# Routed experts on slots of 128 gathered rows, in place of all experts on all tokens

**Profile.** How to read it: one execution, slowest core, us unless ns; L and a number is a source line. 1 busy time by engine, 2 the same in 40 slices (tenths; PEclk the granted TensorE clock), 3 DMA queues, 4 the chain that set the end, 5 groups by cost and what they waited for, 6 DMA issues and landing times. The chain is left out here.

```text
span 1340.5 us, 24240 instructions
## 1 busy us (share of the span) xinstructions
PE 1277.8 (95%) x8340; PEld 1142.1 (85%) x8340; DVE 1021.7 (76%) x2073; ACT 854.8 (64%) x2166; POOL 900.7 (67%) x724
## 2 busy tenths in 40 slices
PE   6699999999999999999999999999999699999997
PEld 5589899889989888989889989988888578888886
DVE  3898988889888998898989898888987555333233
ACT  5677767676867786778677776767666355323232
POOL 1687777787878777887778777778787145424332
PEclk9899999999999999999999999999999899999999
DMA  5000000000001000000000000000002100000000
GB/s 176 1 16 17 9 17 1 25 2 17 1 25 33 17 1 24 1 17 17 9 1 17 17 9 17 1 17 1 9 1 111 59 1 0 17 0 17 1 17 16
DMA packets 19897, 25.38 MB, mean 19 GB/s; under 512 B 3504, under 2 KB 16048, under 8 KB 19392
## 3 DMA queue, kind: packets, MB, share of 16 engines
q1 hardware_dynamic: 19776, 23.83, 5.5%
HBM read 21.73 MB, written 2.10 MB: 18 GB/s over the span
## 5 line engine op out<-in xcount | busy, mean ns | idle before, releaser
L916 POOL TENSOR_TENSOR probs<-probs,row_rec 128x128 f32<-128x128 f32 (+7 forms) x256 | 321.9, 1265 | 77.2 <-DVE row_rec L843 74.5
L921 POOL TENSOR_TENSOR pt_l<-pt_full,pt_h 128x512 fp32r<-128x512 f32 (+3 forms) x256 | 266.0, 1048 | 124.2 <-ACT pt_h L715 123.6
L704 ACT ACTIVATE probs<-s_bank,row_negmax 128x128 f32<-128x128 f32 (+7 forms) x256 | 189.5, 741 | 50.4 <-DVE row_negmax L838 49.5
L838 DVE CUSTOM_DVE_ANT_0 s_bank<-s_bank,causal 128x128 f32<-128x128 f32 (+7 forms) x256 | 192.3, 759 | 26.9 <-PE s_bank L549 26.7
L561 PE MATMUL ring<-ident,probs 128*128 128x128 f32 x1152 | 175.7, 274 | 3.0 <-DVE q_tl L748 0.7
L715 ACT ACTIVATE pt_h<-pt_full 128x512 fp32r<-128x512 f32 (+3 forms) x256 | 118.5, 469 | 80.7 <-DVE pt_full L780 75.4
L780 DVE TENSOR_TENSOR pt_full<-ring,tri 128x512 f32<-128x512 f32 (+3 forms) x256 | 121.7, 484 | 44.7 <-PE ring L568 44.2
L561 PEld LDWEIGHTS ring<-ident,probs 128*128 128x128 f32 x1152 | 136.3, 141 | 18.9 <-issue 3.1
L580 PE MATMUL o_bank<-pt_h,v_h 128*128 128x512 f32 (+3 forms) x384 | 146.3, 381 | 5.9 <-POOL pt_l L921 3.6
L549 PE MATMUL s_bank<-k_th,q_th 128*128 128x384 f32 (+5 forms) x384 | 144.5, 376 | 6.0 <-ACT probs L704 4.6
L1398 DVE TENSOR_TENSOR silu<-b_bank,silu 128x512 f32<-128x512 f32 x56 | 38.7, 691 | 142.5 <-PE b_bank L1128 125.5
(11 more groups left out here) (201 smaller groups left out, 3819.8 us busy)
## 6 DMA issues: line engine op xcount, KB each, us to landing
w_room<-in_L_attn_Wo_dram SPq DMA_DIRECT2D x16, 256.0 KB, 2.8
w_room<-in_L_attn_Wq_dram SPq DMA_DIRECT2D x7, 512.0 KB, 3.7
k_room<-in_xt_dram SPq DMA_DIRECT2D x8, 256.0 KB, 3.9
xs<-_attn_hidden_states_dram SPq DMA_DIRECT2D x1, 2048.0 KB, 10.7
q_room<-in_up_dram SPq DMA_DIRECT2D x1, 1792.0 KB, 6.9
k_room<-in_up_dram SPq DMA_DIRECT2D x1, 1792.0 KB, 10.7
down_raw<-in_down_dram SPq DMA_DIRECT2D x1, 1792.0 KB, 7.3
out_dram<-z SPq DMA_DIRECT2D x3, 512.0 KB, 3.1
```

The costliest lines, as they stand in the source:

```text
L704: act.activation(in_halves(probs[i], i, (i + 1) * P // 2), in_halves(s_bank[t % 2], i), ACT.Exp, scale=-1.0, bias=neg_max[:, i:i + 1], acc ...
L838: dve.tensor_tensor_reduce(scores, scores, mask, -1.0, 3e38, ALU.add, ALU.min, neg_max[:, i:i + 1]).then_inc(sems["row_max"], 1)
L916: pool.tensor_tensor(probs[i][:, :], probs[i][:, :], row_rec[:, i:i + 1].to_broadcast([P, (i + 1) * P]), ALU.mult).then_inc(sems["norm"], 1)
L921: pool.tensor_tensor(pt_l[:, n % RING, a:], pt_full[:, full_place(step), a:], pt_h[:, n % RING, a:].bitcast(F32), ALU.subtract).then_inc(s ...
```

**Timings so far.**

- median of 3 runs: 1342.06 us (1340.71 to 1342.53)
- the profiled execution: its time, and its span: 1342.31 us, 1340.5 us
- PE busy over the span: 1277.8 us (95%)
- the expert stage: 1060.0 to 1340.5 us
- routing of the first 512 tokens ends: 1079.9 us
- four transposes of 128x128 in this stage: 0.66 us
- the last matmul ends: 1332.5 us

**Reference program.**

```python
# x: (2048, 256) after attention and layer norm; E = 8, K = 2, I = 176
probs = softmax(x @ gate_w.T)
topk_p, topk_i = top_k(probs, 2)
comb = (one_hot(topk_i, 8) * topk_p[..., None]).sum(axis=1)      # (2048, 8), two entries per row
h = silu(einsum('nc,eic->eni', x, w1)) * einsum('nc,eic->eni', x, w2)
eo = einsum('eni,eci->enc', h, w3)
y = einsum('enc,ne->nc', eo, comb)
sh = silu(x @ sw1.T) * (x @ sw2.T) @ sw3.T                       # shared expert, width 352
out = layernorm(x + y + sh)
```

**Modification.** Per batch of 1024 tokens, the two choices of each token are ranked by expert on the chip (matmuls with a triangle of ones, then a chain of vector operations). Each expert gets a whole number of slots of 128 rows, 23 in all per batch. 16 indirect DMAs from POOL scatter the tokens' rows to slots in DRAM; SP loads a slot; it is transposed, split, multiplied with the expert's weights, which PE takes at an offset read into a register, transposed again, multiplied down and stored; 16 indirect DMAs fetch the two results of each token, and DVE adds them, weighted, to the shared result. The scatter buffers are filled with other rows during the attention, so that unused rows hold finite numbers. The routed weights (now whole rows of 352 columns per expert) are split by ACT, POOL and DVE; the second half of the up weights and the down weights are loaded in this stage. The shared expert stays on 4 blocks of 512.

```diff
+                if g in (1, 4):
+                    fill(sp, g // 4)
...
-NM = E * I // P
-MT = SH + NM
 NBLK = B * T // QW
-HOLD = 2
-FINISH = 2
-HALF_UP = MT // 2
-LOW_ON_DVE = 4
+HALF_I = I // 2
+SLOTS_B = (K * T + E * (P - 1)) // P
+NSLOT = B * SLOTS_B
+ROWS_B = SLOTS_B * P
+MOST = K * T // P
+XRING, YRING = 8, 4
+ROW_CONST = E + MOST + E * E + SLOTS_B
+RU_LOTS = CT * E // 2
+RD_LOTS = E // 2
+POOL_LOTS = 6
 
 
 def expert_plan():
 
 
-    def tile(i, k):
-        return [("UP", i, k)] + ([("DOWN", i, k - HOLD)] if k >= HOLD else [])
-
-    plan = [("STAT",), ("DEV",), ("LN", 0), ("UPW", 0), ("X1", 0), ("GATE",), ("UPW", 1), ("UP", 0, 0), ("LOGITS", 0), ("UPW", 2), ("BACK", 0),
-            ("ROUTE", 0, 0), ("ROUTE", 0, 1), ("ROUTE", 0, 2), ("UP", 0, 1), ("DOWNW", 0), ("LN", 1), ("UPW", 3), ("UP", 0, 2), ("COMB", 0), ("DOWN", 0, 0), ("PICK",), ("UPW", 4)]
-    beside = {3: [("DOWNW", 1), ("X1", 1), ("LN", 2), ("UPW", 5)], 4: [("LOGITS", 1), ("UPW", 6)], 5: [("BACK", 1), ("DOWNW", 2), ("X1", 2), ("UPW", 7)],
-              6: [("LOGITS", 2), ("LN", 3), ("UPW", 8)], 7: [("BACK", 2), ("DOWNW", 3), ("X1", 3), ("UPW", 9)],
-              8: [("LOGITS", 3), ("UPW", 10)], 9: [("BACK", 3), ("DOWNW", 4), ("ROUTE", 1, 0), ("UPW", 11)], 10: [("ROUTE", 1, 1), ("UPW", 12)],
-              11: [("DOWNW", 5), ("ROUTE", 1, 2), ("UPW", 13)], 12: [("DOWNW", 6)]}
-    for k in range(SH, MT):
-        plan += tile(0, k) + beside.get(k, [])
-    for i in range(1, NBLK):
-        for k in range(HOLD):
-            plan += [("UP", i, k), ("DOWN", i - 1, MT - HOLD + k)] + ([("COMB", i)] if k == 0 else [])
-        plan += [("FINISH", i - 1)]
-        for k in range(HOLD, MT):
-            plan += tile(i, k)
-    return plan + [("DOWN", NBLK - 1, MT - HOLD), ("DOWN", NBLK - 1, MT - 1), ("LAST",)]
+    def shared(i, k):
+        return [("UP", i, k)] + ([("DOWN", i, k - 1)] if k else [])
+
+    def slot(n):
+
+        first, last = n // SLOTS_B * SLOTS_B, (n // SLOTS_B + 1) * SLOTS_B - 1
+        out = []
+        if n <= last:
+            out.append(("SUP", n))
+        if n + 2 <= last:
+            out.append(("T1", n + 2))
+        if n > first:
+            out.append(("T2", n - 1))
+        if n > first + 1:
+            out.append(("SDOWN", n - 2))
+        return out
+
+    def slots(b, beside):
+        first, last = b * SLOTS_B, (b + 1) * SLOTS_B - 1
+        out = [("T1", first), ("T1", first + 1)]
+        for n in range(first, last + 1):
+            out += slot(n) + beside.get(n - first, [])
+        return out + [("T2", last), ("SDOWN", last - 1), ("SDOWN", last)]
+
+    plan = [("STAT",), ("DEV",), ("LN", 0), ("GATE",), ("X1", 0), ("LN", 1), ("X1", 1), ("LOGITS", 0), ("LOGITS", 1), ("BACK", 0), ("BACK", 1),
+            ("ROUTE", 0, 0), ("SU", 0), ("SU", 1), ("ROUTE", 0, 1), ("SU", 2), ("SD",), ("UP", 0, 0), ("ROUTE", 0, 2), ("UP", 0, 1), ("ORDER",), ("RANK", 0), ("ROUTE", 0, 3),
+            ("DOWN", 0, 0), ("SCATTER", 0), ("RU", 0), ("UP", 0, 2), ("DOWN", 0, 1), ("RU", 1), ("UP", 1, 0), ("DOWN", 0, 2), ("RU", 2), ("SHARED", 0),
+            ("RU", 3), ("UP", 1, 1), ("DOWN", 1, 0), ("RU", 4), ("RU", 5), ("UP", 1, 2), ("LN", 2), ("RU", 6), ("LN", 3), ("DOWN", 1, 1), ("RU", 7), ("DOWN", 1, 2), ("SHARED", 1),
+            ("RD", 0), ("RD", 1), ("RD", 2), ("RD", 3)]
+    plan += slots(0, {0: [("X1", 2)], 1: [("X1", 3)], 2: [("LOGITS", 2)], 3: [("LOGITS", 3), ("BACK", 2)], 4: [("BACK", 3), ("ROUTE", 1, 0)], 6: [("ROUTE", 1, 1)],
+                      8: [("ROUTE", 1, 2)], 9: [("RANK", 1)], 10: [("ROUTE", 1, 3), ("SCATTER", 1)]})
+    plan += slots(1, {0: [("GATHER", 0)], 12: [("ADD", 0, 0)], 14: [("ADD", 0, 1)], 16: [("ADD", 0, 2)], 18: [("ADD", 0, 3), ("SPREAD", 0)], 20: [("CLOSE", 0)]})
+    plan += [("GATHER", 1)]
+    for i in (2, 3):
+        for k in range(SH):
+            plan += [("UP", i, k)] + ([("DOWN", i, k - 1)] if k else [("DOWN", 2, SH - 1), ("SHARED", 2)] if i == 3 else [])
+    plan += [("DOWN", 3, SH - 1), ("SHARED", 3)]
+    for q in range(4):
+        plan += [("ADD", 1, q), ("LAST", q)]
+    return plan
...
+    if name in ("SU", "SD", "RU", "RD"):
+        return {"w_high": 1, ("w_low" if low_on_vector(step) else "w_low_pool"): 1}
...
+def low_on_vector(step):
+
+    return step in (("SU", 0), ("SU", 1)) or step[0] == "RD" or (step[0] == "RU" and step[1] >= POOL_LOTS)
...
+            def load(n):
+                b, s = divmod(n, SLOTS_B)
+                if n >= XRING:
+                    upto(sp, "turned", ("T1", n - XRING))
+                sp.dma_start(rows[:, n % XRING, :], xg[b][s * P:(s + 1) * P, :]).then_inc(rows_in[n % XRING], 16)
+
+            def store(n):
+                b, s = divmod(n, SLOTS_B)
+                upto(sp, "s_out", ("SDOWN", n))
+                sp.dma_start(yg[b][s * P:(s + 1) * P, :], y_rows[:, n % YRING, :]).then_inc(rows_out[n % YRING], 16)
+
+            upto(sp, "w_low_pool", ("RU", E // 2 - 1))
+            upto(sp, "w_high", ("RU", E // 2 - 1))
+            sp.dma_start(ru_raw[1], up_d[:, 1, :, :]).then_inc(in_ru, 16)
+            upto(sp, "w_low_pool", ("SD",))
+            upto(sp, "w_low", ("SU", 1))
+            sp.dma_start(rd_raw, down_d).then_inc(in_rd, 16)
+            for b in range(B):
+                first = b * SLOTS_B
+                sp.wait_ge(scattered[b], 16 * K * NT)
+                for n in range(first, first + XRING - 1):
+                    load(n)
+                for n in range(first, first + SLOTS_B):
+                    store(n)
+                    if n + XRING - 1 < first + SLOTS_B:
+                        load(n + XRING - 1)
+            for half in range(2):
+                sp.wait_ge(S["last_ln"], half + 1)
+                at = half * UNIT
+                sp.dma_start(out[at * P:(at + UNIT) * P, :].rearrange("(j p) c -> p j c", p=P), acc[:, at:at + UNIT, :]).then_inc(out_done, 16)
+            for q in range(4):
+                upto(sp, "last_ln", ("LAST", q))
+                at = NT + 2 * q
+                sp.dma_start(out[at * P:(at + 2) * P, :].rearrange("(j p) c -> p j c", p=P), acc[:, 2 * q:2 * q + 2, :]).then_inc(out_done, 16)
+            sp.wait_ge(out_done, 16 * 6)
...
+                if name == "RANK":
+                    b = step[1]
+                    upto(pe, "route", ("ROUTE", b, 2))
+                    upto(pe, "order_moved", ("ORDER",))
+                    bank_free(pe, "c", step)
+                    counted = bank_of("c", step)[:, 0:(NT + 1) * E].rearrange("p (j e) -> p j e", e=E)
+                    pe.matmul(counted[:, 0:NT, :], order[:, 0, :], mask[:, :, :], start=True, stop=False, skip_group_check=True)
+                    for j in range(NT):
+                        last = pe.matmul(counted[:, j + 1:, :], order[:, 1, :], mask[:, j:j + 1, :].to_broadcast([P, NT - j, E]), start=False,
+                                         stop=(j == NT - 1), skip_group_check=True)
                     last.then_inc(S["c_bank_full"], 1)
...
+                if name == "T1":
+                    n = step[1]
+                    pe.wait_ge(rows_in[n % XRING], 16 * (n // XRING + 1))
+                    bank_free(pe, "b", step)
+                    for c in range(CT):
+                        last = pe.transpose(bank_of("b", step)[:, c * P:(c + 1) * P], rows[:, n % XRING, c * P:(c + 1) * P], ident[:, :])
+                    last.then_inc(S["turned"], 1)
+                if name == "SUP":
+                    n = step[1]
+                    b, s = divmod(n, SLOTS_B)
+                    if s == 0:
+                        upto(pe, "route", ("ROUTE", b, 3))
+                        weight_ready(pe, ("RU", POOL_LOTS - 1))
+                        weight_ready(pe, ("RD", RD_LOTS - 1))
+                    e = bass.DynSlice(pe.value_load(expert_i[0:1, b, s:s + 1], min_val=0, max_val=E - 1), 1)
+                    of_slot[n] = e
+                    upto(pe, "in_low", ("T1", n))
+                    bank_free(pe, "a", step)
+                    passes = passes_of(range(CT), in_h, in_l, ru_h, ru_l)
+                    for m, (x, wt, c) in enumerate(passes):
+                        last = pe.matmul(bank_of("a", step)[:, 0:2 * I], x[:, n % 2, c, :], wt[:, c, e, :], start=(m == 0), stop=(m == len(passes) - 1))
+                    last.then_inc(S["up"], 1)
+                if name == "T2":
+                    n = step[1]
+                    upto(pe, "s_prod", ("SUP", n))
+                    bank_free(pe, "c", step)
+                    for a in range(2):
+                        last = pe.transpose(bank_of("c", step)[0:HALF_I, a * P:(a + 1) * P], s_hid[:, n % 2, a * HALF_I:(a + 1) * HALF_I], ident[:, :])
+                    last.then_inc(S["c_bank_full"], 1)
+                if name == "SDOWN":
+                    n = step[1]
+                    e = of_slot[n]
+                    upto(pe, "h_low", ("T2", n))
+                    bank_free(pe, "y", step)
```

(236 more changed lines are left out.)

379 lines of the change are left out of this document (157 added, 222 removed).

**Forecast.** PE was taken to bound the expert stage, with serial parts around it: first slot at 1134 us, 129 us of slots to 1263, then store, fetches and additions to a span of 1293 us; time 1295 us, range 1262 to 1340.

**Effect.** The kernel now needs 0.98% less time.

The changed kernel takes 1328.55 us (median of 4 runs, 1328.15 to 1330.89) against 1341.67 us before: a ratio of 0.9902, 95% interval 0.9890 to 0.9914, so 1% faster, 13 us, where 47 us (3.5%) were forecast. It lies within the forecast range of 1262 to 1340 us, but less than a third of the forecast gain came. The profiled execution has a span of 1326.3 us.

What follows compares the result with a forecast made beforehand.

Steps and rivals of the forecast that it cites:

- What the change removes: Steady expert stage, PE busy throughout: 44 routed tiles and blocks of 25 matmuls, 4.4 us each, about 193 us, go away.
- The slot's pace: Expert stage: 46 slots at 2.8 us, 2.3 us of it PE's matmuls and transposes, together 129 us.
- registers and hops: Within each slot: register loads and the hops to ACT and DVE, put at 0.5 us.
- The first slot: Before the slots: ranking to 1092 us, scatter to 1111, then splits and a weight load bring the first slot to 1134 us.
- The end: After slots end at 1263 us: store 3 us, 16 fetches 19 us beside shared work, additions, norm and output 8 us.
- The way to a slower kernel: PE's clock at half, slot 3.6 us (37 us more), indirect DMA 2 us (26 us more): 1358 us; slower given 0.11.

Runs made afterwards that it cites:

- half a scatter: Changed kernel with four up-weight splits ahead of the scatter, and only first choices of the first batch scattered (8 indirect DMAs, not 16): 1308.05 us, ratio 0.9749.

**Why the prediction missed: the matmuls shrank as forecast, the stretches around them did not.**

**The main cause of the small gain.** The change takes 60 us out of the routed matmuls (193 us to 133 us), and 46 us come back before and behind them, where indirect DMAs, weight splits, loads and additions stand one behind the other and PE waits or no longer has anything to do. Both ends were tried. Four weight splits moved ahead of the scatter in POOL's queue, and with them the weight loads that wait for them, gave 1312.55 us instead of 1328.55, with the first slot 13.6 us earlier: this queue order alone costs more than the whole change gains (13 us). At the other end, leaving out 26 us of shared matmuls (work that the result needs) gave only 1313.3 us: the 16 fetches, which can't start before the last slot is stored, run beside them and end no earlier. Leaving out half of those fetches as well gave 1308.3 us.

**What the change removes: right.** The forecast took 44 times a routed tile of one block at 4.4 us, 193 us, from a stretch of the old kernel in which PE never idled (800 matmuls in 140 us), and that work is gone.

**The slot's pace: the sum came within 4 us, its parts did not, so that is in part luck.** 2.8 us a slot, 129 us in all, was forecast from the distance of matmul starts at 256 and 512 columns and half a microsecond for registers and hops. It is 2.89 us on average, 133 us; 4.9 of the 133 are the gap between the batches, where PE ends the first batch at 1212.9 us and waits for the first rows of the second, whose loads stand in SP's queue behind the first batch's last stores. In an undisturbed row of slots at full clock the pace is down to 2.13 us, less than the 2.3 us that the forecast had for PE's own work alone:

```profile
1188.73 0.33 PE L1312 MATMUL a_bank<-ru_h,in_h 128*128 x1
1188.90 0.32 PE L1312 MATMUL a_bank<-ru_l,in_h 128*128 x1
...
1190.86 0.33 PE L1312 MATMUL a_bank<-ru_h,in_h 128*128 x1
1191.03 0.32 PE L1312 MATMUL a_bank<-ru_l,in_h 128*128 x1
```

The estimate of 0.16 us for 352 columns held (0.17 and 0.16 us between starts); the four transposes, put at 0.66 us, took 0.36 us (1189.70 to 1190.06). With all slots on one expert's weights at a fixed address the kernel took 1320.7 us, 7 to 8 us less, and its slots 8.9 us less, so register and address were at most 0.19 us of the half microsecond on average. The rest of the 133 us was in things for which the forecast had no term: the gap, the second batch's own transposes, gate matmuls and ranking between the slots (7 us of PE's busy time and the waits for them), and 18 us of slots at the lower clock (0.50 granted from 1146.5 to 1150.4, 1184.5 to 1187.9, 1217.8 to 1222.0 and 1269.8 to 1276.6 us; the first stretch follows PE's stop of 26.5 us, the third the gap). A slot's six matmuls of 352 columns took 1.92 us there (1185.36 to 1187.28) and 0.97 at full clock, so by estimate the lower clock cost half of those 18 us. How the rest divides was not tried.

**The first slot: this step failed by 12.5 us** (1134 us forecast, 1146.5 measured). The scatter began where it was forecast (1092.9 us for 1092). The price of an indirect DMA, for which no row existed, was set at 1.2 us and is 1.27 us between starts; but 16 of them meet two pauses of 2 us, so the scatter took 24.1 us for 19. With four splits of 1.64 us, for 1.8, POOL was 5.4 us late (1123.6 us for 1118.2). The larger part, 7.1 us, came behind it. For the load of the second half of the up weights, two more splits and the splits on DVE the forecast had 16 us, where 22.9 passed (1123.6 to 1146.5): 7.0 for that load and 15.9 behind it. Two things were missing there. One is the rest of DVE's queue, which was without a break from 1134.0 us on: the last shared tile of that block, two norms of four tiles, two up splits, two sums, and then 4.6 us of down splits. The other is the load of the down weights, 1408 KB like that of the up weights and issued right behind it: ACT waited for it until 1139.2 us, 8.6 us after the up weights, so with an otherwise empty queue DVE's down splits could have begun only some 0.5 us earlier than they did (an estimate: ACT's four splits of these weights took 3.9 us, so the first one ended near 1140.2 us, and DVE began at 1140.7).

**The end: this step failed by 17 us** (30 us from the last slot to the end forecast, 46.8 measured). Fetches and shared tiles do run side by side, but for 26.6 us instead of 22: the forecast priced only the last store and the fetches, and by its own 0.175 us a matmul the six shared tiles of 24 matmuls beside them are 25 us, the longer of the two. The larger part came behind them. There the forecast put 8 us for additions, norm and output, read off the old end, which closed 512 tokens from PSUM. The new one closes 1024 tokens with two additions for each tile, and the plan places all four quarters behind the last shared tile: 20.2 us in all, 1.3 for the last tile's sum, 16 for the quarters at 4.07 us from one to the next, and 3 for the output. With the additions of two quarters moved into DVE's gaps the end was 4 us shorter.

The three misses, 12.5 + 4 + 17 us, are the 33 us between the forecast span of 1293 us and the 1326.3 us measured.

**The way to a slower kernel** that was named, a slot of 3.6 us and indirect DMAs of 2 us, did not come: a slot was 2.89 us on average and an indirect DMA 1.27 us, 1.5 with the pauses of the first scatter. PE's clock was at half in the gap (0.50 granted from 1120 to 1140 us) and in the 18 us of slots named above, but not throughout.

**What to carry to other kernels.**

Cutting matmul work by choosing rows moves the limit to what the choice itself needs: rank, scatter, load at the start, fetch and add at the end. Price those two serial chains queue by queue, every engine's and every load, and not only the one that seems slowest, before counting the matmuls saved; here they gave back 46 of 60 us. Put work that doesn't depend on the ranking (splits, weight loads) ahead of the indirect DMAs in POOL's queue, and expect a price and a next chain: the moved splits slowed the ranking beside them by 4 us, then the scatter was the next wait, and after half a scatter the shared matmuls and DVE's queue with its splits.

**What the hardware showed that was not expected.**

- An indirect DMA of 128 rows of 1 KB holds POOL for 0.95 us and follows the last one after 1.27 us; in the first scatter POOL idles 2.0 us after the seventh and the fourteenth of them, in the second 3.95 and 2.53 us at the same places, and in the last fetches not once (1283.1 to 1305.0 us for 16). Where the pause comes from was not tried.
- POOL and DVE hold each other up. Two DVE comparisons of 128x64 took 0.36 us in the changed kernel, and 3.24 us in the kernel with four splits moved ahead of the scatter, where they ran beside those splits: each about as long as one split (1.64 us). The Trainium skill, "SBUF — State Buffer", section "Who interferes with whom", says that a DVE tensor_tensor with both inputs in SBUF contends with GpSimd's reads and that the second to issue waits until the first has finished. The trace agrees by these numbers, as both the comparisons and POOL's splits read two operands from SBUF.
- In the kernel with the moved splits an indirect DMA took 3.70 us beside DVE's split of 88x1024, which has both inputs in SBUF, and 0.96 us without. By the rule of that section this would follow if the call reads its row numbers through the port that the split holds; the trace shows the delay, and whether it arises in that read no run here shows.
- A register that chooses the weights costs PE at most 0.19 us on average for a slot of 16 matmuls and transposes (46 slots took 8.9 us less with one expert at a fixed address). From one slot to the next, over the same eight slots of the first batch at full clock, it was 2.13 to 2.14 us with the fixed address and 2.12 to 2.4 us with the register, so some slots pay nothing.
